# One merged 128-row projection of u, and two normalisations moved from VectorE to ScalarE

## The diff under test

The two projections become one of 128 rows: B stands at rows 0, 32 and 64 (and C at row 96), and the four quarters of dt fill the 16 rows behind each. `W_dt` is loaded into the matching rows, with zeros in the others, so that the dt projection reads all 128 rows. The steps `b3` and `b3_out` are gone, and `b3_high` and `b3_rest` read rows 0 to 95 of `xdb`. Behind that, x + LayerNorm(x) of both batches and `xn` of batch 1 are made by ScalarE as scale times x plus bias, two tiles per step, spread over several states; VectorE makes the 128 x 8 scales and biases only. The B and C rows go to DRAM by two transfers instead of one, and `W_dt` comes by four.

```diff
 ALONE = (
...
-    + [("xdb", 0), ("xdb_out", 0), ("b3", 0), ("b3_out", 0), ("dt", 0, 0), ("dt", 0, 1), ("softplus", 0)]
+    + [("xdb", 0), ("xdb_out", 0), ("dt", 0, 0), ("dt", 0, 1), ("softplus", 0)]
 BESIDE = [
-    [("z", 0, 0), ("z", 0, 1)],
-    outs("z", 0) + [("x", 1, 0, 0)],
-    [("x", 1, 0, 1), ("norm", 1, 0), ("root", 3)],
+    [("z", 0, 0), ("z", 0, 1), ("x1", 0, 0)],
+    outs("z", 0) + [("x", 1, 0, 0), ("x1", 0, 2)],
+    [("x", 1, 0, 1), ("norm", 1, 0), ("root", 3), ("x1", 0, 4)],
     [("x_out", 1, 0), ("x", 1, 1, 0)],
-    [("x", 1, 1, 1), ("norm", 1, 4), ("root", 4)],
-    [("x_out", 1, 1), ("z", 1, 0), ("z", 1, 1)],
+    [("x", 1, 1, 1), ("norm", 1, 4), ("root", 4), ("x1", 0, 6)],
+    [("x_out", 1, 1), ("z", 1, 0), ("z", 1, 1), ("xn", 1, 0)],
     outs("z", 1) + [("silu", 1)],
-    [("xdb", 1), ("b3", 1)],
-    [("xdb_out", 1), ("b3_out", 1), ("b3_high", 1), ("dt", 1, 0), ("dt", 1, 1)],
+    [("xdb", 1), ("xn", 1, 2)],
+    [("xdb_out", 1), ("b3_high", 1), ("dt", 1, 0), ("dt", 1, 1), ("xn", 1, 4)],
     [("softplus", 1), ("norm", 1, 5), ("b3_rest", 1)],
-    [("du", 1), ("b3_mid", 1)],
+    [("du", 1), ("b3_mid", 1), ("xn", 1, 6)],
...
-    [("x", 2, 0, 1)],
+    [("x", 2, 0, 1), ("x1", 1, 0)],
...
-    [("x", 2, 1, 1)],
+    [("x", 2, 1, 1), ("x1", 1, 2)],
...
-    [("x", 3, 0, 1)],
+    [("x", 3, 0, 1), ("x1", 1, 4)],
...
-    [("x", 3, 1, 1)],
+    [("x", 3, 1, 1), ("x1", 1, 6)],
...
-    [("xdb_out", 3), ("b3", 2)],
-    [("b3_out", 2), ("b3_high", 2), ("dt", 2, 0), ("dt", 2, 1), ("dt", 3, 0)],
-    [("dt", 3, 1), ("softplus", 2), ("b3_rest", 2)],
-    [("b3", 3), ("b3_mid", 2)],
-    [("b3_out", 3), ("b3_high", 3), ("b3_low", 2)],
-    [("b3_rest", 3), ("du", 2)],
+    [("xdb_out", 3), ("b3_high", 2), ("dt", 2, 0), ("dt", 2, 1)],
+    [("dt", 3, 0), ("b3_rest", 2)],
+    [("dt", 3, 1), ("softplus", 2), ("b3_mid", 2)],
+    [("b3_high", 3), ("b3_low", 2)],
+    [("b3_rest", 3)],
+    [("du", 2)],
     [("b3_mid", 3), ("half_turn", 0)],
...
# GpSimd, before the first scan
-            pool.wait_ge(mamba_w_loaded, 16 * N_MAMBA)
+            pool.wait_ge(wx_loaded, 16)
             for part in range(3):
-                ins = g.tensor_copy(wb3_sb[:, :, 32 * part:32 * part + NST], wx_sb[:, :, RANK:RANK + NST])
+                g.tensor_copy(wproj[:, :, 32 * part:32 * part + NST], wx_sb[:, :, RANK:RANK + NST])
+            g.tensor_copy(wproj[:, :, B3:B3 + NST], wx_sb[:, :, RANK + NST:])
+            for j in range(RANK // NST):
+                ins = g.tensor_copy(wproj[:, :, 32 * j + NST:32 * (j + 1)], wx_sb[:, :, j * NST:(j + 1) * NST])
...
# ScalarE
+                elif name == "x1":
+                    lo = args[0]
+                    act.wait_ge(x1_scales, k + 1)
+                    act.wait_ge(xn_ready, 2 * k + 2)
+                    for t in range(lo, lo + 2):
+                        ins = s.activation(x_of(k)[:, t, :], x_of(k)[:, t, :], ACT.Identity, scale=one_rstd[:, t:t + 1],
+                                           bias=minus_mean_rstd[:, t:t + 1])
+                    if lo + 2 == TILES:
+                        ins.then_inc(x1_ready, 1)
+                elif name == "xn":
+                    lo = args[0]
+                    act.wait_ge(xn_scales, 1)
+                    for t in range(lo, lo + 2):
+                        ins = s.activation(xn[:, t, :], x_of(k)[:, t, :], ACT.Identity, scale=rstd2[:, t:t + 1],
+                                           bias=minus_mean_rstd2[:, t:t + 1])
+                    if (lo + 2) % HT == 0:
+                        ins.then_inc(xn_ready, 1)
...
# VectorE, norm_step: part 5, then part 4
-                    for t in range(TILES):
-                        ins = v_.tensor_scalar(x_of(b)[:, t, :], x_of(b)[:, t, :], one_rstd[:, t:t + 1], mean_rstd[:, t:t + 1],
-                                               ALU.mult, ALU.subtract)
-                    ins.then_inc(x1_ready, 1)
+                    v_.scalar_tensor_tensor(minus_mean_rstd[:, :], mv[:, :, 0], -1.0, rstd[:, :], ALU.mult, ALU.mult).then_inc(x1_scales, 1)
...
-                    normalise(b, xn, rstd2, 0, TILES, xn_ready, HT)
+                    v_.scalar_tensor_tensor(minus_mean_rstd2[:, :], mv[:, :, 0], -1.0, rstd2[:, :], ALU.mult, ALU.mult).then_inc(xn_scales, 1)
...
# TensorE
-                        ins = mm(ps[0:rows, bank, :], w[:, h, :], u[:, b, h, cols(k)], start=(h == 0), stop=(h == EH - 1))
+                        ins = mm(ps[:, bank, :], wproj[:, h, :], u[:, b, h, cols(k)], start=(h == 0), stop=(h == EH - 1))
...
-                    mm(ps[:, side_bank((f"dt{h}", k), 0), :], wdt_v[:, h, :], xdb[0:RANK, cols(k)], start=True, stop=True)\
+                    mm(ps[:, side_bank((f"dt{h}", k), 0), :], wdt_v[:, h, :], xdb[:, cols(k)], start=True, stop=True)\
```

More of the change, by code:

```diff
@@ L120, in side_use @@
         return [("half", k, 1)]
-    if name in ("turn", "xdb", "b3"):
+    if name in ("turn", "xdb"):
         return [(name, k, 1)]
@@ L163, in build @@
         wx_sb = sb("wx_sb", [P, EH, RANK + 2 * NST])
-        wdt_sb = sb("wdt_sb", [RANK, E])
+        wproj = sb("wproj", [P, EH, P])
+        wdt_sb = sb("wdt_sb", [P, E])
         wout_sb = sb("wout_sb", [P, EH, D])
@@ L189, in build @@
         bsel = sb("bsel", [B3, NST, P], BF16)
-        wb3_sb = sb("wb3_sb", [P, EH, B3])
         b3 = sb("b3", [B3, BATCH, SEQ], BF16)
@@ L204, in build @@
         one_rstd = sb("one_rstd", [P, TILES])
-        mean_rstd = sb("mean_rstd", [P, TILES])
+        minus_mean_rstd = sb("minus_mean_rstd", [P, TILES])
+        minus_mean_rstd2 = sb("minus_mean_rstd2", [P, TILES])
         u = sb("u", [P, BATCH, EH, SEQ])
@@ L210, in build @@
         du = sb("du", [P, BATCH, EH, SEQ])
-        xdb = sb("xdb", [RANK + 2 * NST, SEQ])
+        xdb = sb("xdb", [P, SEQ])
         ebuf = sb("ebuf", [P, SEQ])
@@ L255, in build @@
         win_loaded = sem("win_loaded")
+        wx_loaded = sem("wx_loaded")
         conv_w_loaded = sem("conv_w_loaded")
@@ L259, in build @@
         consts_made = sem("consts_made")
-        wb3_ready = sem("wb3_ready")
+        wproj_ready = sem("wproj_ready")
+        wdt_cleared = sem("wdt_cleared")
         pool_chain = sem("pool_chain")
@@ L273, in build @@
         x1_ready = sem("x1_ready")
+        x1_scales = sem("x1_scales")
+        xn_scales = sem("xn_scales")
         var_ready = sem("var_ready")
@@ L354, in b3_full @@
         def b3_full(k):
-            return du[0:B3, k // NCH, 0, cols(k)]
+            return xdb[0:B3, cols(k)]
         def xT_of(b):
@@ L370, in build @@
         w1_v = w1_sb[:, :].rearrange("k (p c) -> k c p", c=FC)
-        N_WIN, N_SMALL, N_MAMBA, N_LATE = 2, 4, 3, 9
+        N_WIN, N_SMALL, N_MAMBA, N_LATE = 2, 4, 1 + RANK // NST, 9
         block = ctx.enter_context(nc.Block())
@@ L381, in _ @@
             sp.dma_start(convw_sb, conv_w.rearrange("e o k -> (e o k)").partition_broadcast(P)).then_inc(conv_w_loaded, 16)
-            sp.dma_start(wx_sb[:, :, :], w_x.rearrange("(p c) r -> p c r", c=EH)).then_inc(mamba_w_loaded, 16)
-            sp.dma_start(wdt_sb[:, :], w_dt).then_inc(mamba_w_loaded, 16)
+            sp.dma_start(wx_sb[:, :, :], w_x.rearrange("(p c) r -> p c r", c=EH)).then_inc(wx_loaded, 16)
             sp.dma_start(a_sb[:, :, :], a_log.rearrange("(p c) n -> p c n", c=EH)).then_inc(small_w_loaded, 16)
@@ L388, in _ @@
             sp.dma_start(half_of(0, 1), x_dram[0][:, HT:, :]).then_inc(x_rest_loaded, 16)
+            sp.wait_ge(wdt_cleared, 1)
+            for j in range(RANK // NST):
+                sp.dma_start(wdt_sb[32 * j + NST:32 * (j + 1), :], w_dt[j * NST:(j + 1) * NST, :]).then_inc(mamba_w_loaded, 16)
             sp.dma_start(wout_sb[:, :, :], w_out.rearrange("(p c) d -> p c d", c=EH)).then_inc(mamba_w_loaded, 16)
@@ L402, in _ @@
                 sp.wait_ge(side_copied, DONE["xdb", q])
-                sp.dma_start(bc_dram[b, :, c * CH:(c + 1) * CH], xdb[RANK:RANK + 2 * NST, cols(q)]).then_inc(c_stored, 16)
-                sp.wait_ge(c_stored, 16 * (q + 1))
+                sp.dma_start(bc_dram[b, NST:, c * CH:(c + 1) * CH], xdb[B3:B3 + NST, cols(q)]).then_inc(c_stored, 16)
+                sp.dma_start(bc_dram[b, 0:NST, c * CH:(c + 1) * CH], xdb[0:NST, cols(q)]).then_inc(c_stored, 16)
+                sp.wait_ge(c_stored, 32 * (q + 1))
                 for g in range(NST // 2):
@@ L457, in _ @@
             chain.link(g.memset(minus_one[:, :], -1.0))
-            chain.link(g.memset(wb3_sb[:, :, :], 0.0))
+            g.memset(wdt_sb[:, :], 0.0).then_inc(wdt_cleared, 1)
             root(0)
-            pool.wait_ge(mamba_w_loaded, 16 * N_MAMBA)
+            pool.wait_ge(wx_loaded, 16)
             for part in range(3):
-                ins = g.tensor_copy(wb3_sb[:, :, 32 * part:32 * part + NST], wx_sb[:, :, RANK:RANK + NST])
-            ins.then_inc(wb3_ready, 1)
+                g.tensor_copy(wproj[:, :, 32 * part:32 * part + NST], wx_sb[:, :, RANK:RANK + NST])
```

(41 more changed lines are left out.)

## What the kernel has to compute

```python
x = x + mamba(layernorm(x))          # the change acts here
x = x + ffn(layernorm(x))
x = x + attention(layernorm(x))
x = x + ffn(layernorm(x))

def mamba(h):                        # h = layernorm(x), itself the residual of the block
    xz = rmsnorm(h, norm_w) @ W_in   # 128 -> 2*256
    u, z = silu(causal_conv4(xz[:, :256])), xz[:, 256:]
    dbl = u @ W_x                    # 256 -> 64 (dt) + 16 (B) + 16 (C)
    delta = softplus(dbl[:, :64] @ W_dt + b_dt)
    # 16 states n per channel e: h[e,n] = exp(delta*A[e,n])*h[e,n] + delta*u*B[n]; y = sum_n h*C[n]
    y = scan(u, delta, -exp(A_log), B, C) + u * D
    return h + (y * silu(z)) @ W_out
```

## Where the time went without the edit

| | us |
|---|---|
| time, median of 3 runs (lowest, highest) | 483.4 (482.59, 484.95) |
| profiled execution: its own time | 481.76 |
| profiled execution: span | 480.0 |
| PE busy in the span | 382.4 (80%) |
| DVE busy | 376.8 (78%) |
| ACT busy | 254.6 (53%) |
| POOL busy | 259.3 (54%) |

### Its profile

How to read it: one execution, slowest core, us unless ns; L and a number is a source line. 1 busy time by engine, 2 the same in 40 slices (tenths; PEclk the granted TensorE clock), 3 DMA queues, 4 the chain that set the end, 5 groups by cost and what they waited for, 6 DMA issues and landing times. The chain is left out here.

```text
span 480.0 us, 4903 instructions
## 1 busy us (share of the span) xinstructions
PE 382.4 (80%) x1408; PEld 215.6 (45%) x1408; DVE 376.8 (78%) x649; ACT 254.6 (53%) x440; POOL 259.3 (54%) x268
## 2 busy tenths in 40 slices
PE   2959976887999665846998879987769797799785
PEld 1414322432443223633454435643347574488564
DVE  6999969977599867365999999999938984265466
ACT  2354586442566665534655554545527783443563
POOL 3828755665478794231978776777744615000430
PEclk9969988998999989788999988999979998999979
DMA  7144404250004232000122150000000000000001
GB/s 194 58 148 153 137 20 160 90 166 9 1 15 159 94 116 67 1 0 0 46 88 76 57 157 20 0 1 0 2 0 0 23 0 23 1 0 2 0 1 44
DMA packets 17915, 25.54 MB, mean 53 GB/s; under 512 B 2080, under 2 KB 7008, under 8 KB 17888
## 3 DMA queue, kind: packets, MB, share of 16 engines
q1 hardware_dynamic: 17888, 25.23, 16.8%
HBM read 23.92 MB, written 1.31 MB: 53 GB/s over the span
## 5 line engine op out<-in xcount | busy, mean ns | idle before, releaser
L487 POOL TENSOR_TENSOR prod<-hs,c_all 128x512 f32<-128x512 f32 x128 | 163.2, 1298 | 80.2 <-DVE hs L949 49.7
L1279 PE MATMUL ps<-prod,ident 128*128 128x512 f32 x256 | 130.2, 629 | 8.4 <-POOL prod L487 5.0
L650 ACT ACTIVATE ps<-delta,a_sb 128x512 f32<-128x512 f32 x128 | 88.1, 692 | 75.6 <-DVE hs L949 74.3
L932 DVE TENSOR_TENSOR dbu<-ps,du 128x512 f32<-128x512 f32 x112 | 72.1, 679 | 15.7 <-PE ps L1273 15.5
L949 DVE TENSOR_TENSOR_SCAN hs<-ps,state,dbu 128x512 f32<-128x512 f32 x64 | 78.3, 1265 | 6.0 <-issue 6.0
L949 DVE TENSOR_TENSOR_SCAN hs<-ps,dbu 128x512 f32<-128x512 f32 x64 | 74.5, 1205 | 5.8 <-issue 4.9
L1279 PEld LDWEIGHTS ps<-prod,ident 128*128 128x128 f32 x256 | 49.8, 200 | 57.4 <-issue 35.0
L441 POOL TENSOR_TENSOR rstd<-var_eps,minus_half 128x4 f32<-128x4 f32 (+1 forms) x15 | 16.6, 1106 | 97.8 <-DVE var_eps L818 93.4
L1273 PE MATMUL ps<-b,bsel 96*128 96x512 bf16 x64 | 25.8, 403 | 36.9 <-DVE dbu L932 35.1
L1340 PEld LDWEIGHTS ps<-w_sb,u 128*128 128x128 f32 x256 | 35.2, 205 | 19.8 <-DVE u L999 12.6
L1340 PE MATMUL ps<-w_sb,u 128*128 128x128 f32 x256 | 37.4, 293 | 8.0 <-DVE u L999 8.0
(11 more groups left out here) (124 smaller groups left out, 526.6 us busy)
## 6 DMA issues: line engine op xcount, KB each, us to landing
c_all<-bc_scratch SPq DMA_DIRECT2D x32, 512.0 KB, 3.7
b_rows<-bc_scratch SPq DMA_DIRECT2D x4, 1024.0 KB, 8.6
out_dram<-x_tok SPq DMA_DIRECT2D x4, 256.0 KB, 2.3
x_tok<-ttn_a_hidden_states_dram SPq DMA_DIRECT2D x2, 256.0 KB, 2.7
hs<-in_L_attn_a_conv_w_dram SPq DMA_DIRECT2D x1, 512.0 KB, 4.2
x_tok<-ttn_a_hidden_states_dram SPq DMA_DIRECT2D x1, 512.0 KB, 4.7
w_sb<-in_L_ffn_W_dram SPq DMA_DIRECT2D x2, 256.0 KB, 3.7
win_sb<-in_L_attn_a_W_in_dram SPq DMA_DIRECT2D x1, 256.0 KB, 3.1
```

Of the source, the lines that this page charges most:

```text
L487: g.tensor_tensor(prod[:, sl, :], hs[:, sl, :], c_row, ALU.mult).then_inc(prod_ready, 1)
L650: s.activation(ps[:, DA + h, :], delta[:, b, h, c * CH:(c + 1) * CH], ACT.Exp, scale=a_sb[:, h, bass.ds(i * NPT + r, 1)]).then_inc(dA_read ...
L932: v_.tensor_tensor(dbu[:, (2 * r + h) % SLOTS, :], ps[:, BB, :], du[:, b, h, c * CH:(c + 1) * CH], ALU.mult)\
L1279: mm(ps[:, YY + h, :], ident[:, :], prod[:, (2 * r + h) % SLOTS, :], start=is0(i) and r == 0, stop=True, skip_group_check=True).then_inc(y ...
```

## A guess before measuring

Limits alternate beside batch 0's scans: VectorE gapless in long stretches, ScalarE jammed once, TensorE full at batch 1's convolutions and projections. 1.7 + 3.5 + 1.5 + 2 - 1 = 7.7 us, taken as 7: 476.5 us, range 471.5 to 481.5.

## On the chip

Change in run time: -0.88%.

The changed kernel takes 480.02 us (median of 5 runs, 478.51 to 480.41) against 484.2 us before (5 runs, 482.59 to 485.61): the ratio is 0.9912, with a 95% interval of 0.9892 to 0.9933. A second timing gave 479.51 against 483.87 us, ratio 0.9915 (0.9887 to 0.9944). The kernel is 4.2 us faster.

A forecast was written before the change was run, and what follows sets the result against it.

The forecast's parts named there:

- 1.7 us before the first scan: Before the first scan: B's parts start from the first copy with VectorE free, so the chain begins 1.7 us earlier.
- xn worth 1.5 us: Beside batch 0's scans: VectorE loses 3.3 us of xn; 1.5 counted, as TensorE's convolutions are nearly full and feed ScalarE's jam.
- less 1 us for the first pair of activations: In front of ScalarE's jam around 60 us: two of the 24 new small activations lie there, charged 1 us.
- x + LayerNorm of batch 1, 3.5 of 3.9 us: Beside batch 0's scans: VectorE loses 3.9 us where it is full and TensorE is not; 3.5 counted.
- Two projections of batch 1 worth 2 us on TensorE: Beside batch 0's scans: two removed projections fall where TensorE and VectorE are both full; 2 of 3.8 us counted.
- Nothing gives it back behind batch 0: Behind batch 0: the summed gain of 7.7 us is kept, since each stage waits for the one before it.
- The other side, 24 activations of 0.35 us on the scans' path: Beside batch 0's scans: each activation delays a scan by 0.35 us, 8.4 us in all, outweighing about 4 us; time 488 us.

## Afterwards

### Why the prediction was right in direction and range, and too high in size

The main cause of the gain is that VectorE no longer makes the two norms of batch 1 in one go between scans, and no longer makes x + LayerNorm of batch 0 in front of the parts of B. It is measured by the start of the first scan of each state (0 to 31 are batch 0), compared between the kernels: the lead is how much earlier it comes. Each of the two kernels was profiled twice; the first profiles are meant where nothing else is said. xn of batch 1 brought 1.8 us, x + LayerNorm of batch 1 2.1 us and, together with the merged projection, the stretch before the first scan 1.9 us. Moving the norms alone gave 2.0 us (ratio 0.9954, 0.9932 to 0.9976), merging the projections alone nothing (0.9998, 0.9978 to 1.0017), both 4.2 us (0.9912, 0.9892 to 0.9933). With the norms alone xn brought the same 1.8 us, but x + LayerNorm only 0.4, beside matmuls that took 3.78 us at half the clock instead of 2.16; that it would bring about 2.0 there at the full clock is an estimate. The prediction summed 7.7 us and said 7, that is 476.5 us within 471.5 to 481.5; the time was 480.0. Its steps, one by one:

- **1.7 us before the first scan, because the parts of B can start from the first copy and VectorE is free.** Right: from the end of that copy to the first scan it was 9.14 us before and 7.20 after, 1.9 us less. It takes both halves of the change. With the norms left on VectorE the merged copy was ready at 24.22 us and VectorE took it at 25.73, and only 0.3 us was won; with the norms alone nothing was (9.14).
- **xn worth 1.5 us, less 1 us for the first pair of activations, in front of the stretch around 60 us where ScalarE is full and VectorE idles (ScalarE's jam).** The net of 0.5 was too small: at the first scan behind it 2.8 us were won, and 1.0 of them were lost in the two states after, 1.8 net. The step that failed is the 1 us charged to the pair. With the pair moved behind the jam the net was 1.84 us instead of 1.77: ScalarE waits for TensorE's z projection, which VectorE's relief does not hasten.
- **x + LayerNorm of batch 1, 3.5 of 3.9 us.** Over-sized; 2.1 us came (2.6 in the second profile of the kernel after). The next limits stood close behind. Timeline of the kernel before:

```profile
73.32 0.69 ACT L579 ACTIVATE delta<-ps,bdt_sb 128x512 f32<-128x512 f32 x1 [0.54 <-PE ps L1260]
...
74.44 3.94 DVE L875 TENSOR_SCALAR x_tok<-x_tok,one_rstd,mean_rstd 128x128 f32<-128x128 f32 x8
...
78.30 0.68 DVE L901 TENSOR_TENSOR b_rest<-du,b 96x512 f32<-96x512 f32 x1
...
79.50 2.32 DVE L949 TENSOR_TENSOR_SCAN hs<-ps,dbu 128x512 f32<-128x512 f32 x2
```

  and of the kernel after:

```profile
71.06 2.50 POOL L498 TENSOR_TENSOR prod<-hs,c_all 128x512 f32<-128x512 f32 x2 [0.88 <-DVE hs L975]
...
71.64 0.69 ACT L589 ACTIVATE delta<-ps,bdt_sb 128x512 f32<-128x512 f32 x1 [0.84 <-PE ps L1284]
...
72.34 1.76 DVE L928 TENSOR_TENSOR b_rest<-xdb,b 96x512 f32<-96x512 f32 x1
...
75.39 2.34 DVE L975 TENSOR_TENSOR_SCAN hs<-ps,dbu 128x512 f32<-128x512 f32 x2 [0.69 <-ACT ps L679]
```

  The subtraction for B's parts now runs beside GpSimd's products and takes 1.76 us, 1.08 more than its 0.68 alone. The scan then waits 0.69 us for the exponential. That is late on ScalarE behind a softplus, which itself waited 0.84 us for TensorE, and two table loads of 1.28 us (ACT_TABLE_LOAD). 3.94 - 1.08 - 0.69 = 2.17, about the 2.13 that the lead gained. In the second profile of this kernel ScalarE waited 0.39 us for TensorE and the scan 0.22 for the exponential, and 2.59 us came. The Trainium skill, "SBUF — State Buffer", section "Who interferes with whom", says that a VectorE instruction with two inputs in SBUF and a GpSimd instruction that reads SBUF exclude each other, and the one that comes second waits until the first is done. The trace agrees within some 0.1 us: the products end at 73.56 us and the subtraction 0.54 us later, where its own 0.68 us behind them would end it 0.68 later; and GpSimd's next operation, which starts at 73.51, takes 1.72 us where the same one took 1.26 in the kernel before.
- **Two projections of batch 1 worth 2 us on TensorE.** This step failed: the lead grew by 0.2 us over those states, with the merged projection alone as well. TensorE was quicker (before, the last softplus waited 1.97 us for its matmul, after 0.50), but the change also put two casts of 1.25 us between this softplus and the exponentials of the next state, on ScalarE, and the prediction, which looked at the steps taken out and not at where the others slid to, did not see them. With the casts one step later the scans there came 1.3 us earlier; 0.8 of that was lost again two states on, where VectorE's parts then stood together, and the time (481.2 us, 478.5 to 485.5) did not improve.

```profile
155.23 0.69 ACT L579 ACTIVATE delta<-ps,bdt_sb 128x512 f32<-128x512 f32 x1 [1.97 <-PE ps L1260]
```

```profile
149.80 0.69 ACT L589 ACTIVATE delta<-ps,bdt_sb 128x512 f32<-128x512 f32 x1 [0.50 <-PE ps L1284]
...
151.80 0.62 ACT L645 CAST b<-b_rest 32x512 bf16<-32x512 f32 x1
152.44 0.61 ACT L646 CAST b_mid<-b_rest 32x512 bf16<-32x512 f32 x1
```

- **Nothing gives it back behind batch 0.** Partly wrong, and partly chance. From the last scan of batch 0 to the first of batch 1 both profiles after took 54.2 and 54.5 us, those before 51.8 and 53.8. The difference of 0.5 to 0.7 us against the longer one repeats in two variants of the changed kernel with a few steps moved (54.5 and 54.4), and its cause stays open; the rest is where TensorE's low stretches of the clock fall.
- **The first four states, of which the prediction says nothing.** The kernel after lost 0.56 us there, 0.48 of it where one tiny VectorE operation took 0.63 instead of 0.17 us beside a product on GpSimd.
- **The other side, 24 activations of 0.35 us on the scans' path.** It did not come. They took 0.48 us on average and 0.44 in a pair (0.88), more than estimated from the wider copy, but from state 10 to 25, with ten of them, the lead changed by 0.16 us. They lie in ScalarE's idle time.

The steps of the scans sum up to 1.9 - 0.6 + 1.8 + 2.1 - 0.2 + 0.2 = 5.2 us (5.3 before rounding) over the first profile of before; the medians are 4.2 to 4.4 us apart. So the range held in part because errors went both ways: the sum had 3 us too much for x + LayerNorm and the projections, and about 1.5 too little for xn and the start. The missing 1 us cannot be settled from two profiles of each, since one kernel moved between its own two profiles by 0.9 us at the start (about half of it the clock), by 1.7 us at state 18 and by 1.9 us behind batch 0. But state 18 points to a part of it. It was slow in all five profiles with the norms on ScalarE and in one of the three with the norms on VectorE; against the profile of before that was fast there, the changed kernel won 3.6 and 4.1 us from the end of the projection's copy to the last state of batch 0, and not 5.3 and 5.8. The timed runs point the same way: the granted clock over a whole run had the median 0.938 in two sets of 25 and 11 runs of the kernel before, and 0.930 and 0.927 in the two sets of the changed kernel. Among the 25 the three at 0.924 to 0.928 took 485.5 to 486.3 us and the thirteen at 0.938 and more 483.3 to 485.2. Whether the change itself makes the clock fall more often, or TensorE only has less to do, is not shown.

### What to carry to other kernels

Where work is taken off an engine, read what stands next behind it: here 3.94 us were removed and 2.13 won, because an operation behind it ran into GpSimd and the scan then waited 0.69 us for the exponentials. A list of steps that is packed again is itself a change: ask of each step that slid forward what it now stands in front of. Two halves can need each other, as the norms (2.0 us alone) and the projection (nothing alone) did for 4.2 us: a result that is ready earlier is worth only as much as its reader is free.

### What the runs showed of the hardware

TensorE's clock has two levels (granted clock 0.50 and 1.00 of full in the stretches above), and where the low stretches fall differs between executions of one kernel. In the kernel before, the same 16 convolution matmuls took 8.96 us in one profile and 9.47 in the other, and in the kernel after 9.86 (timelines, start and busy time first):

```profile
10.49 8.96 PE L1236 MATMUL ps<-xnT,wconv 128*128 128x512 f32 x16 [0.67 <-ACT xnT L581]
```

```profile
10.89 9.47 PE L1236 MATMUL ps<-xnT,wconv 128*128 128x512 f32 x16 [0.68 <-ACT xnT L581]
```

```profile
10.71 9.86 PE L1262 MATMUL ps<-xnT,wconv 128*128 128x512 f32 x16 [0.68 <-ACT xnT L591]
```

Each began some 0.7 us behind the end of the first transposes, when their copy was there. The starts of neighbouring matmuls then lay 0.85 us apart (the very first 1.02) four times in the first, five times in the second and six times in the third, and 0.43 us apart once the clock was up. TensorE's first instruction also came at 8.7 to 10.5 us, and both together put the end of the first projection's copy anywhere from 22.7 to 24.6 us in the eight profiles; of the 0.9 us between the two profiles of before, 0.4 lie ahead of TensorE's first instruction and 0.5 in these matmuls. The Trainium skill, "TensorE: Matmul & The Clock Gate", section "What's actually happening", says that the check which raises the clock runs on its own and does not start with the kernel, so that this moment varies by some 0.5 us to either side. The trace agrees that it varies, and by more than that: the sixteen matmuls took 8.96 to 9.86 us over all eight profiles, which at these spacings is a moment that moves by some 1.8 us in all (an estimate).

Later in the kernel, at state 18, TensorE was idle for 3.04 us in all eight profiles, and the four matmuls behind took 1.98 us in two of them and 2.70 to 3.60 in six; of the two profiles of the kernel before, one shows each. A profile that is compared with another at 1 us should therefore be cut at fixed pieces of work, as the scans here, and not at the start of the span.
